# Edge lists rounded up to single blocks of 32 columns in a graph-attention stage, with one branch for each block of a pair

### Which function is being tuned?

```
h = (x_flat @ W_gat).reshape(M, HEADS, NUM_EXPERTS)       # M = 8192 tokens
src = jnp.concatenate([edge_index[0], loops]); dst = jnp.concatenate([edge_index[1], loops])
e = jax.nn.leaky_relu(a_src[src] + a_dst[dst], negative_slope=0.2)
e_max = jax.ops.segment_max(e, dst, num_segments=M)
ee = jnp.exp(e - e_max[dst])
denom = jax.ops.segment_sum(ee, dst, num_segments=M)
agg = jax.ops.segment_sum(h[src] * alpha[:, :, None], dst, num_segments=M)   # alpha = ee / denom[dst]
```

### What does the change do?

The length of the lists is rounded up to single blocks of 32 columns. `limits` gets one entry per block (64 in place of 32), and three counts are kept in place of one: the blocks with b = 0, those with b = 1, and all. Every loop over pairs keeps its 31 or 32 iterations, but has a branch for each of the two blocks in place of one for the pair (`each_block`). SP reads the counts just before its loop, where it read the count at the head of `graph_sync`. VectorE reads the third count behind its loop.

```diff
--- before.py
+++ after.py
@@ -81,7 +81,7 @@
         pool8 = sb("pool8", [P, 8])
         pooled = sb("pooled", [P, 1])
         span = sb("span", [P, 4])
-        pairs_i = sb("pairs_i", [P, 1], I32)
+        blocks_i = sb("blocks_i", [P, 3], I32)
 
 
         W = {}
@@ -222,8 +222,8 @@
         starts = spare(NB)
         total = spare(1)
         spec_n = spare(NT)
-        limits = spare(NW // 2)
-        list_w = spare(NW // 2)
+        limits = spare(NW)
+        list_w = spare(NW)
         list_r = spare(8)
         list_f = spare(8)
         list_i = spare(8, I32)
@@ -1349,10 +1349,19 @@
             step(v.scalar_tensor_tensor(pos, part, span[:, 3:4], pos, ALU.mult, ALU.add))
 
 
-        def pairs_in_use(eng):
+        def blocks_in_use(eng):
 
             eng.wait_ge(S("pairs"), 1)
-            return eng.value_load(pairs_i[0:1, 0:1], min_val=1, max_val=NW // 2)
+            return [eng.value_load(blocks_i[0:1, b:b + 1], min_val=1, max_val=NW // 2) for b in range(2)]
+
+        def each_block(eng, first, body):
+
+            used = blocks_in_use(eng)
+            with eng.Fori(first, NW // 2) as i:
+                for b in range(2):
+                    with eng.If(i < used[b]):
+                        body(i, b)
+            return used
 
         col_iota = chan_mem[:, TOK // 2:TOK // 2 + EPP]
         list_of = chan_mem[:, TOK // 2:TOK].bitcast(BF16)
@@ -1403,11 +1412,7 @@
             a.wait_ge(S("s3_same"), 1)
             for b in range(2):
                 window(0, b, True)
-            pairs = pairs_in_use(a)
-            with a.Fori(1, NW // 2) as i:
-                with a.If(i < pairs):
-                    for b in range(2):
-                        window(i, b)
+            each_block(a, 1, window)
             a.wait_ge(S("s3_across_in"), 1)
             nc.scalar.activation(last_t[0:ROW, 2, 1:P + 1], last_t[0:ROW, 1, 1:P + 1], ACT.Exp).then_inc(S("s3_across_exp"), 1)
             nc.scalar.activation(last_t[0:ROW, 3, 1:P + 1], last_t[0:ROW, 5, 1:P + 1], ACT.Exp).then_inc(S("s3_across_exp"), 1)
@@ -1455,19 +1460,21 @@
             link(v.tensor_copy(seg_size[:, :], counted[:, 0:NT]))
             link(v.tensor_copy(spec_n, counted[:, NT:NB]))
 
-            link(v.tensor_scalar(limits, list_w, float(2 * WIN * P), None, ALU.mult))
-            link(v.memset(limits[:, 0:1], -1.0))
+            link(v.tensor_scalar(limits, list_w, float(WIN * P), None, ALU.mult))
+            link(v.memset(limits[:, 0:2], -1.0))
             link(v.tensor_scalar(limits, limits, total, None, ALU.is_lt))
             link(v.tensor_reduce(span[:, 1:2], limits, AX, ALU.add))
-            link(v.tensor_copy(pairs_i[:, 0:1], span[:, 1:2]))
+            link(v.tensor_reduce(span[:, 2:4], limits.rearrange("p (i b) -> p b i", b=2), AX, ALU.add))
+            link(v.tensor_copy(blocks_i[:, 0:2], span[:, 2:4]))
+            link(v.tensor_copy(blocks_i[:, 2:3], span[:, 1:2]))
             v.sem_inc(S("pairs"), 1)
 
             link(v.tensor_scalar(span[:, 0:1], iota_p, span[:, 1:2], None, ALU.mult))
             link(v.tensor_scalar(list_f, list_r, span[:, 0:1], None, ALU.add))
-            link(v.tensor_scalar(list_i, list_f, float(2 * WIN), None, ALU.mult))
+            link(v.tensor_scalar(list_i, list_f, float(WIN), None, ALU.mult))
             v.sem_inc(S("list_at"), 1)
 
-            link(v.tensor_scalar(span[:, 0:1], span[:, 1:2], float(2 * WIN), None, ALU.mult))
+            link(v.tensor_scalar(span[:, 0:1], span[:, 1:2], float(WIN), None, ALU.mult))
             link(v.reciprocal(span[:, 1:2], span[:, 0:1]))
             link(v.tensor_scalar(span[:, 2:3], span[:, 0:1], -1.0, None, ALU.mult))
             link(v.tensor_scalar(span[:, 3:4], span[:, 0:1], -1.0, float(EPP), ALU.mult, ALU.add))
@@ -1567,15 +1574,12 @@
 
             for b in range(2):
                 window(0, b, True)
-            pairs = pairs_in_use(v)
-            with v.Fori(1, NW // 2) as i:
-                with v.If(i < pairs):
-                    for b in range(2):
-                        window(i, b)
+            each_block(v, 1, window)
+            all_blocks = v.value_load(blocks_i[0:1, 2:3], min_val=2, max_val=NW)
 
 
             end = val[:, 0:ACC, 0]
-            v.wait_ge(S("s3_kept"), pairs * 2)
+            v.wait_ge(S("s3_kept"), all_blocks)
             link(v.tensor_copy(last[:, 0, :], end[:, 0:ROW]))
             link(v.tensor_copy(last[:, 1, :].rearrange("p (h k) -> p h k", k=PER), end[:, ROW:ACC].unsqueeze(2).broadcast_to([P, HEADS, PER])))
             link(v.tensor_tensor(join[:, 0:1], join[:, 0:1], join[:, 1:2], ALU.mult))
@@ -1679,7 +1683,6 @@
             link(v.tensor_scalar(scores, gates[:, :, 4:8].rearrange("p (b t) e -> p t b e", b=B), 1.0 / HEADS, None, ALU.mult))
 
         def graph_sync(sp):
-            pairs = pairs_in_use(sp)
             sp.wait_ge(S("s3_last_dst"), 1)
             sp.dma_start(prev_dst[1:P, :], last_dst[0:P - 1, :]).then_inc(S("s3_prev_dst"), 16)
             rows_v = row_d.rearrange("(t p) f -> p t f", p=P)
@@ -1693,11 +1696,10 @@
             sp.dma_start(a_dst_e[:, :, :].rearrange("p j h -> p (j h)"), start_d.rearrange("(p j) h -> p (j h)", p=P)).then_inc(S("s3_starts_in"), 16)
             out_v = sums_d.rearrange("(p j) f -> p j f", p=P)
 
-            with sp.Fori(0, NW // 2) as i:
-                with sp.If(i < pairs):
-                    for b in range(2):
-                        sp.wait_ge(S("s3_sums"), 2 * i + b + 1)
-                        sp.dma_start(out_v[:, bass.ds((2 * i + b) * WIN, WIN), :], sums[:, b, :, :]).then_inc(s_yout[b], 16)
+            def store(i, b):
+                sp.wait_ge(S("s3_sums"), 2 * i + b + 1)
+                sp.dma_start(out_v[:, bass.ds((2 * i + b) * WIN, WIN), :], sums[:, b, :, :]).then_inc(s_yout[b], 16)
+            each_block(sp, 0, store)
 
         def graph_pool(g):
             def at(ap):
@@ -1718,16 +1720,14 @@
             g.wait_ge(S("s3_starts_in"), 16)
             g.indirect_dma_start(out=a_dst_e[:, 0, :], out_offset=None, in_=adst_d[:, :], in_offset=at(first_i[:, 0:1])).then_inc(S("s3_adst"), 16)
             gather(1)
-            pairs = pairs_in_use(g)
-            with g.Fori(1, NW // 2) as i:
-                with g.If(i < pairs):
-                    for b in range(2):
-                        g.wait_ge(S("s3_idx_next"), 2 * i + b - 1)
-                        g.wait_ge(S("s3_msg"), 2 * i + b - 1)
-                        g.sem_inc(S("s3_pool_go"), 1)
-                        gather(b)
+            def next_gather(i, b):
+                g.wait_ge(S("s3_idx_next"), 2 * i + b - 1)
+                g.wait_ge(S("s3_msg"), 2 * i + b - 1)
+                g.sem_inc(S("s3_pool_go"), 1)
+                gather(b)
+            used = each_block(g, 1, next_gather)
             for b in range(2):
-                g.wait_ge(s_yout[b], pairs * 16)
+                g.wait_ge(s_yout[b], used[b] * 16)
                 g.sem_inc(S("s3_pool_go"), 1)
             for T in range(NT):
                 g.indirect_dma_start(out=tok_end[:, T, :], out_offset=None, in_=sums_d[:, :], in_offset=at(end_i[:, T:T + 1])).then_inc(S("s3_tok_end"), 16)
@@ -1820,8 +1820,8 @@
             g.iota(iota_c[:, :], pattern=[[-2048, 8]], base=0, channel_multiplier=0, allow_small_or_imprecise_dtypes=True).then_inc(S("c_made"), 1)
             g.iota(bound, pattern=[[P, NB]], base=KEY_BASE + 1, channel_multiplier=1).then_inc(S("c_made"), 1)
             g.iota(bound_d, pattern=[[P, NB]], base=1, channel_multiplier=1, allow_small_or_imprecise_dtypes=True).then_inc(S("c_made"), 1)
-            g.iota(list_w, pattern=[[1, NW // 2]], base=0, channel_multiplier=0, allow_small_or_imprecise_dtypes=True).then_inc(S("c_made"), 1)
-            g.iota(list_r, pattern=[[4, 8]], base=0, channel_multiplier=0, allow_small_or_imprecise_dtypes=True).then_inc(S("c_made"), 1)
+            g.iota(list_w, pattern=[[1, NW]], base=0, channel_multiplier=0, allow_small_or_imprecise_dtypes=True).then_inc(S("c_made"), 1)
+            g.iota(list_r, pattern=[[8, 8]], base=0, channel_multiplier=0, allow_small_or_imprecise_dtypes=True).then_inc(S("c_made"), 1)
             for t, x in ((ident[:, :], 0.0), (ident2[:, :], 0.0), (shift_down, 1.0), (shift_wrap, 1.0), (last_row, 1.0), (ones_f[:, :], 1.0), (ones_b[:, :], 1.0), (ident_b[:, :], 0.0), (gsel[:, :], 1.0), (centre[:, :], 0.0), (averages[:, :], 0.0), (eps[:, 0:1], 1e-6), (eps[:, 1:2], 1e-5)):
                 g.memset(t, x).then_inc(S("c_made"), 1)
             g.wait_ge(S("c_made"), 22)
```

### What did one profiled run look like?

One profiled execution on the slowest core, in us unless ns is written; L12 is line 12 of the kernel. 1 busy time (PEld: TensorE's weight loads), 2 busy tenths in 40 slices (PEclk: granted clock), 3 DMA queues, 4 the chain that ended last, 5 costly groups with the idle time before them and its releaser, 6 DMA issues.

```text
span 2888.0 us, 19046 instructions
## 1 busy us (share of the span) xinstructions
PE 1377.0 (48%) x6550; PEld 631.6 (22%) x6550; DVE 1452.8 (50%) x2087; ACT 627.2 (22%) x983; POOL 845.3 (29%) x902
## 2 busy tenths in 40 slices
PE   1022112998886000000000001088996899978889
PEld 0021112683233000000000000023454322224432
DVE  7999999536757031101110111455614655557566
ACT  1010000116510000000000000164202566640033
POOL 2000000673012787777777776300000000000000
PEclk8555555558987555555555555589997999989989
DMA  9920000000004311111111111001000000000000
GB/s 225 204 43 0 0 0 15 11 14 10 1 21 14 30 43 19 14 19 19 19 19 14 19 19 14 5 1 23 0 1 1 4 1 0 1 6 0 0 1 30
DMA packets 62550, 63.68 MB, mean 22 GB/s; under 512 B 42992, under 2 KB 57216, under 8 KB 60928
## 3 DMA queue, kind: packets, MB, share of 16 engines
q1 hardware_dynamic: 35424, 52.53, 8.8%
q0 software_dynamic: 27040, 10.02, 3.5%
HBM read 21.99 MB, written 40.50 MB: 22 GB/s over the span
## 4 chain that ended last, share of the span: by engine, by line
PE 38%; DVE 23%; POOL 23%; issue 10%; ACT 1%; POOLq 0%; DMA 0%; DVEq 0%; SPq 0%; ACTq 0%
POOL rows L1716 19%; DVE keys L1982 11%; PE bank L817 9%; PE bank L510 8%; PE bank L547 7%; PE bank L450 2%; PE bank L418 2%; POOL tok_end L1733 2%; POOL scratch_start L1708 2%; PE bank L532 2%; DVE x_pair L1327 2%; PE bank L960 1%; PE bank L969 1%; PE bank L543 1%; PE bank L979 1%
## 5 line engine op out<-in xcount | busy, mean ns | idle before, releaser
L1716 POOL DMA_INDIRECT rows<-scratch_row,idx_ring x576 | 565.1, 981 | 175.5 <-issue 175.5
L1376 PE MATMUL bank<-ident,last 128*20 128x128 f32 x3 | 0.8, 410 | 827.5 <-DVEq L1584 827.5
L740 DVE TENSOR_TENSOR hid<-hid,bank 128x512 f32<-128x512 f32 (+1 forms) x320 | 273.0, 895 | 226.7 <-PE bank L532 225.5
L1982 DVE TENSOR_TENSOR keys<-keys 128x1024 f32<-128x1024 f32 (+1 forms) x388 | 353.6, 953 | 7.5
L510 PE MATMUL bank<-wide,weights_odd 64*128 64x512 f32 x896 | 269.3, 683 | 110.6 <-ACT hid L614 109.9
L614 ACT ACTIVATE hid<-bank,weights_odd 128x512 f32<-128x512 f32 x448 | 280.9, 684 | 182.5 <-PE bank L510 180.7
L1549 DVE COPY idx_ring<-src_i 128x32 int32 (+1 forms) x18 | 3.7, 208 | 582.3 <-DMA rows<-scratch_row,idx_ring 582.1
L1860 POOL DMA_INDIRECT keys<-scratch_sorted,weights_odd x128 | 125.6, 981 | 542.5 <-DVEq L2035 499.9
L547 PE MATMUL bank<-hid,weights_odd 128*64 128x512 f32 x896 | 242.3, 621 | 0.5 <-DVE hid L740 0.5
L817 PE MATMUL bank<-wide,weights_even 128*128 128x512 f32 x416 | 185.5, 601 | 1.5 <-issue 1.5
L1376 PEld LDWEIGHTS bank<-ident,last 128*20 128x20 f32 x3 | 0.3, 114 | 828.0 <-DVEq L1584 828.0
(11 more groups left out here) (407 smaller groups left out, 2071.0 us busy)
## 6 DMA issues: line engine op xcount, KB each, us to landing
scratch_sums<-wide SPq DMA_DIRECT2D x12, 2048.0 KB, 72.6
rows<-scratch_row,idx_ring POOLq DMA_INDIRECT x576, 2.4
scratch_sums<-sums SPq DMA_DIRECT2D x18, 384.0 KB, 2.6
scratch_start<-wide SPq DMA_DIRECT2D x2, 2048.0 KB, 16.8
a_dst_e<-scratch_start SPq DMA_DIRECT2D x1, 4096.0 KB, 12.9
keys<-scratch_sorted,weights_odd POOLq DMA_INDIRECT x136, 2.3
x_pair<-in_x SPq DMA_DIRECT2D x1, 2048.0 KB, 8.0
edge_i<-in_L_ffn_edge_index SPq DMA_DIRECT2D x1, 2048.0 KB, 13.1
```

The costliest lines, as they stand in the source:

```text
L740: v.tensor_tensor(blocks, blocks, bank[4 + b][:, :].unsqueeze(1).broadcast_to([P, KS, 512]), ALU.mult).then_inc(S("scaled"), 1)
L1716: g.indirect_dma_start(out=rows[:, b, c, :], out_offset=None, in_=row_d[:, :], in_offset=at(idx_ring[:, b, c:c + 1])).then_inc(s_gath[b], 16)
L1982: m = v.tensor_tensor(o, p, q, op)
```

### What were the times without the change?

| what | value |
|---|---|
| median of 3 runs | 2901.96 us (2898.69 to 2910.04) |
| profiled execution: time / span | 2889.67 us / 2888.0 us |
| TensorE clock granted, mean | 0.704 |
| busy: PE, VectorE, ScalarE, POOL | 1377.0, 1452.8, 627.2, 845.3 us |

### What happened to the run time?

Run time went down by 1.4%.

The changed kernel takes 2865.1 us (median of 4 runs, 2859.68 to 2868.09) against 2903.6 us for the kernel before on the same chip; the ratio is 0.9864, interval [0.9837, 0.9891]. By the medians that is 38.5 us less; 39.7 were forecast, and a time of 2862.3 us.

The account below looks back on a forecast made before the run. The prediction took stage 3's queue of row gathers on POOL (0.944 us plus 0.305 us issue each) as the bound. -40.4 + 0.6 + 0.1 = -39.7 us took 2901.96 to 2862.3 us; range 2846 to 2877 us.

Parts of the forecast that it names:

- How many blocks go: Stage 3's lists: 65,720 edges need 17 blocks of 4,096; the eighteenth, empty but costing 32 gathers, goes.
- Removed, -40.4 us: Stage 3's gather queue on POOL: one block period of 40.37 us goes with block 17's 32 gathers.
- Added in places_vector, +0.6 us: VectorE in places_vector: second reduction and copy, three wider instructions, unhidden; +0.6 us, bounds 0.4 and 1.2.
- Added in the streams, nothing: Engine streams: extra count loads and 24 more taken branches, 5.5 us on POOL, all hidden; 7.0 us of cover stay.
- the bound of 0.52: VectorE's empty iterations, 0.52 us each, at most double, +12.4 us, hidden by its 63.0 us wait for tok_end.
- POOL's last waits, +0.1 us: End of POOL's loop: two last waits swap order, putting the second's arithmetic and mark behind the last store; +0.1 us.
- The sum: Whole kernel: -40.4 + 0.6 + 0.1 = -39.7 us, from 2901.96 to 2862.3 us; chance 0.88.
- the skipped blocks become POOL's bound: Rival, POOL's empty iterations outlast the last store; at 1.76 us each, 14.5 us come back, 2877 us; chance 0.05.
- the point that I gave, 1.13 us: Length of POOL's empty iteration above which the last store no longer ends the wait.
- code has to be loaded again: Rival, POOL's 23 empty iterations: 2.31 us per load; one each gives 2903 us, two 2956 us; chance 0.03.
- the clock gives it back: Rival, TensorE behind stage 3: mean clock 0.94 to 0.90 returns 40 us, 2902 us; chance 0.03.

Follow-up runs that it names:

- 600 instructions in between: Changed kernel plus one never-entered branch around 600 instructions between the two bodies of POOL's loop; ratio 0.9875 to the kernel before.
- five places: Changed kernel plus two never-entered branches, each around 300 instructions, behind each block in POOL's loop; ratio 1.1053 to the kernel before.
- the kernel without empty iterations: Changed kernel with its loops ended at the number of pairs in use; ratio 0.9859 to the kernel before.
- the kernel with eight more skips: Changed kernel plus four branches behind each block in POOL's loop, each around one semaphore mark; ratio 0.9951 to the kernel before.
- with three: Changed kernel plus one never-entered branch around 300 instructions behind each block in POOL's loop; 3077.73 us, single execution.

### Why was the prediction right?

**How many blocks go.** Seventeen, from 65,720 edges at 4,096; the trace has 544 gathers.

**Removed, -40.4 us.** The period held, 40.41 us. The stretch of the gathers shrank by 39.6. A gather's median was 0.947 us in this execution and 0.944 in the one of before, and 544 x 0.003 = 1.6 us is more than the missing 0.8. Among the other kernels with 544 gathers, those with a median of 0.944 (600 instructions in between: 1011.2 to 1711.0; five places) need 699.8 and 700.1 us, those with 0.947 some 701 us. Why an execution has the one or the other was not tried.

**Added in places_vector, +0.6 us.** +0.55: the timeline has the second reduction at 0.22 us, the copy at 0.17, and the wider instructions at +0.01 to +0.03 each.

**Added in the streams, nothing.** Right, by the kernel without empty iterations. The sizes were off. A second skip was taken at 0.23 us and costs 0.16 on POOL, so 9.0 us of the cover stay and not 7.0; on VectorE it costs 0.37 us, within the bound of 0.52, and the empty iterations grew from 12 to 20 us and not to 18. With the branch price of POOL put in everywhere, VectorE's stream would have been taken 3 us too short, behind a cover of 54.

**POOL's last waits, +0.1 us.** The tail grew by 0.4 us. Some 0.15 of it lies behind the landed store, where the two waits changed their order: 1.00 us to the first gather into tok_end in place of 0.85. Another 0.1 is the longer landing of the last gather, and 0.1 SP's start of the last store. Small enough to be one execution.

**The sum.** By the trace the change gives -38.6 us, 1.1 less than the -39.7 of the forecast: 0.8 in the gathers and 0.3 in the tail. That the median lies no more than 2.8 us from 2862.3 is in part luck, since the four runs spread over 8.4 us.

**The rivals.** That the skipped blocks become POOL's bound did not happen, but the kernel with eight more skips shows that it was a matter of size: at 1.97 us for an empty iteration 20.6 us came back, and the point that I gave, 1.13 us, agrees with that: 23 x (1.97 - 1.13) = 19.3.

That code has to be loaded again did not happen in the empty iterations either. One packet of instructions does move between 1190 and 1205 us, at the end of the loops' first pass on VectorE and ScalarE (1202 us), where the kernel before had none behind 1160 us; but from 1205 us to the end of the loop the DMA view of the changed kernel has gathers and stores alone,

```profile
q0 software_dynamic: 13127, 4.23, 9.6%
q1 hardware_dynamic: 2008, 5.48, 2.6%
```

but it is a real mechanism, and dearer than I made it: 3.05 to 3.13 us for each place with two packets, where I took one landing of 2.31 us. By the measured price it would have decided from a loop of three places on (23 x 9.4 us = 216 us against 52 of cover and gain). My ground for its small chance, that the old loop ran without a load, held; what I had not seen is that the number of separate places matters and not the length of the loop or of a skip. The Trainium skill ("Runtime: NRT & Kernel Launch", Instruction fetch mechanics) says that a taken branch waits for a fetch when its target is not in the window of two pages. The runs agree for three and five places, with 3.05 to 3.13 us for each; with one pad of 600 instructions they show that the two need not lie side by side.

That the clock gives it back: the clock did take part in the profiled execution, with 12.46 us ahead of places_vector and 3.3 behind the scores, where the mean fell from 0.94 to 0.93 and not to the 0.90 of the rival. The four runs have means of 0.699 to 0.704 over the whole span, beside 0.704 in the profiled execution of the kernel before, and the medians show nothing of it.

### What carries over to other kernels?

Where a stage is a queue of equal transfers, its time goes by their number, and rounding is worth a look: the last 184 edges had cost two blocks of 40 us, and now cost one. A branch is cheap where the stream that makes it runs ahead of its engine, and it needs a cover with a known end: here 26 us, from the stream's last used branch until the last store has landed, after which every further skip is paid in full (20.6 us for eight more). A loop at run time should keep its code together, here in no more than two places: with three, all three were loaded anew on every empty pass.

### What did the runs show that I had not expected?

The length of a skip does not matter: over 600 instructions it took 0.2 us, over 32 gathers 0.16. The number of places does: 0.95 us per pass with two, 9.4 with three, 15.3 with five.

With loops over blocks of 16 or 8 columns POOL's issue shows four gaps of 2 us, 112 gathers apart, with no cause in the trace; with 32 columns there is none.

One execution's clock, 0.62 in place of 0.70 over 100 us, moved everything behind it by 12.46 us, a third of what the change is worth.
